# Signalling TensorE's edge-stage jobs by a drain instruction instead of by the last matmul

**Profiler page.** The page is one execution under the profiler, slowest core; times in us unless marked ns, Lnnn a source line. Parts: engine busy times, 40 slices in busy tenths (PEclk is TensorE's granted clock), DMA queues, the critical chain, the costliest instruction groups (busy, mean ns, idle before and its releaser), DMA issues.

```text
span 652.5 us, 7929 instructions
## 1 busy us (share of the span) xinstructions
PE 503.3 (77%) x2460; PEld 355.8 (55%) x2460; DVE 394.0 (60%) x888; ACT 248.0 (38%) x425; POOL 301.7 (46%) x328
## 2 busy tenths in 40 slices
PE   4999779999998988999914426684829858378976
PEld 3544359988788837998811101353315526055666
DVE  8999948677278493115625618274816658274565
ACT  7767511121852155110243315261314444314335
POOL 8999655010022037600047757765745766561000
PEclk9999989999999997999966677776858968697989
DMA  7600000000003000007578979998978999750004
GB/s 270 214 1 2 0 4 0 0 1 2 0 1 131 0 1 3 0 0 282 218 287 311 375 228 370 353 353 324 378 237 310 371 325 378 223 155 29 1 2 157
DMA packets 35606, 102.67 MB, mean 157 GB/s; under 512 B 6635, under 2 KB 7277, under 8 KB 35562
## 3 DMA queue, kind: packets, MB, share of 16 engines
q1 hardware_dynamic: 22150, 58.51, 24.3%
q0 software_dynamic: 13344, 43.53, 19.6%
q10 hardware_dynamic: 68, 0.09, 0.0%
HBM read 96.99 MB, written 5.12 MB: 156 GB/s over the span
## 4 chain that ended last, share of the span: by engine, by line
PE 43%; DVE 19%; another core or an unknown queue 11%; issue 10%; ACT 7%; DVEq 3%; POOL 3%; DMA 3%; SPq 0%; ACTq 0%
PE ps L1165 18%; PE ps L1190 9%; PE ps L1288 4%; DVE hot_code L777 4%; DVE ea L985 4%; PE ps L1309 3%; PE ps L1320 3%; POOL xg L486 3%; DVE counts L788 3%; DMA xg<-x_dram,srcT_i 2%; DVEq L993 2%; ACT countsT L579 2%; ACT ea L645 1%; DVE x3T L1000 1%
## 5 line engine op out<-in xcount | busy, mean ns | idle before, releaser
L486 POOL DMA_INDIRECT xg<-x_dram,srcT_i x168 | 169.5, 1009 | 148.3 <-DMA x_dram<-xn 61.2
L1288 PE MATMUL ps<-ea,hot_w 128*32 128x512 f32 x336 | 89.3, 694 | 64.6 <-issue 35.6
L985 DVE TENSOR_TENSOR ea<-ea,xg 128x512 f32<-128x512 f32 x168 | 106.5, 686 | 19.5 <-DMA xg<-x_dram,srcT_i 9.8
L645 ACT ACTIVATE ea<-ea 128x2048 f32<-128x2048 f32 x41 | 78.3, 1911 | 60.1 <-DVE ea L985 40.2
L1000 DVE TENSOR_TENSOR x3T<-x3T,ps 128x128 f32 x84 | 24.2, 288 | 94.3 <-remote 58.2
L1288 PEld LDWEIGHTS ps<-ea,hot_w 128*32 128x32 f32 x336 | 16.9, 119 | 113.8 <-issue 78.3
L423 POOL TENSOR_SCALAR hot_lo<-iota_n,src_loT 128x128 bf16<-128x128 f16 x105 | 67.4, 660 | 2.9 <-PE ps L1120 1.9
L1309 PE MATMUL ps<-x3T,w_s 128*128 128x180 f32 (+4 forms) x224 | 46.3, 368 | 10.0 <-issue 5.7
L1309 PEld LDWEIGHTS ps<-x3T,w_s 128*128 128x128 f32 x224 | 41.1, 223 | 19.3 <-issue 11.2
L777 DVE TENSOR_SCALAR hot_code<-iota_c,codeT 128x380 bf16<-128x380 f16 x168 | 49.3, 353 | 1.6 <-DVE flag L758 0.7
L1165 PE MATMUL ps<-counts,xs_hi 128*128 x120 | 44.3, 369 | 3.1 <-issue 3.0
(11 more groups left out here) (171 smaller groups left out, 924.5 us busy)
## 6 DMA issues: line engine op xcount, KB each, us to landing
ea<-in_edge_attr_dram SPq DMA_DIRECT2D x41, 1024.0 KB
w_s<-in_L_gnn_W_dram SPq DMA_DIRECT2D x5, 1024.0 KB, 9.0
xg<-x_dram,srcT_i POOLq DMA_INDIRECT x168
xn<-in_x_dram SPq DMA_DIRECT2D x3, 768.0 KB, 8.6
x_dram<-xn SPq DMA_DIRECT2D x9, 256.0 KB
out_dram<-xn SPq DMA_DIRECT2D x9, 256.0 KB
w_s<-in_L_gnn_W_dram SPq DMA_DIRECT2D x2, 512.0 KB, 10.3
b_b<-in_L_gnn_b_dram SPq DMA_DIRECT2D x3, 256.0 KB, 9.5
```

The costliest lines, as they stand in the source:

```text
L486: pool.indirect_dma_start(out=xg[0:n, slot, r, :], out_offset=None, in_=x3_dram[:, :], in_offset=bass.IndirectOffsetOnAxis(ap=srcT_i[0:n, ...
L645: act.activation(ea[s][:, :, :], ea[s][:, :, :], ACT.Relu).then_inc(relu_done, 1)
L985: dve.tensor_tensor(ea[s][0:n, r, :], ea[s][0:n, r, :], xg[0:n, slot, r, :], ALU.add).then_inc(add_done, 1)
L1288: ins = pe.matmul(ps[at_w:at_w + EW, 4 + g // 2 % 2, :], hot_w[:, g % RING, 2 * b + r, :], ea[g % RING][:, 2 * b + r, :], start=(r == 0), ...
```

**Old kernel.**

| what | value |
|---|---|
| time, median of 3 runs | 655.45 us (651.58 to 657.54) |
| the profiled execution's own time | 654.24 us |
| its span in the profile | 652.5 us |
| mean granted TensorE clock | 0.893 |
| PE busy (matmuls) | 503.3 us, 77% |
| DVE busy | 394.0 us, 60% |
| POOL busy | 301.7 us, 46% |
| ACT busy | 248.0 us, 38% |
| DMA | 102.67 MB, mean 157 GB/s |

**Computes.**

```python
def _L3_gnn_ref(x, edge_index, edge_attr, W1, b1, W2, b2, gamma, beta):
    src, dst = (edge_index[0], edge_index[1])
    msg = jax.nn.relu(x[src] + edge_attr)
    agg = jax.ops.segment_sum(msg, dst, num_segments=x.shape[0])
    h = x + agg
    h = jax.nn.relu(h @ W1 + b1) @ W2 + b2
    h = x + h
    mean = h.mean(axis=0)
    var = h.var(axis=0)
    h = (h - mean) * jax.lax.rsqrt(var + BN_EPS) * gamma + beta
    return h

    x = _layernorm(x + _L0_gnn_ref(x, edge_index, ...), axis=-1)
    x = _layernorm(x + _L1_gnn_ref(x, edge_index, ...), axis=-1)
    x = _layernorm(x + _L2_gnn_ref(x, L2_gnn_W, L2_gnn_b, src, dst), axis=-1)
    x = _layernorm(x + _L3_gnn_ref(x, edge_index, edge_attr_512, ...), axis=-1)
```

**Patch.** Each of the four jobs of the edge stage on PE raised its semaphore by its last matmul or transpose. Now a drain instruction stands behind the job and raises it. The order of the jobs, the waits and the matmuls are as before.

```diff
@@ scatter
                 for r in range(2):
                     for b in range(NB):
                         at_w = EW * (g % 2 * NB + b)
-                        ins = pe.matmul(ps[at_w:at_w + EW, 4 + g // 2 % 2, :], hot_w[:, g % RING, 2 * b + r, :], ea[g % RING][:, 2 * b + r, :],
+                        pe.matmul(ps[at_w:at_w + EW, 4 + g // 2 % 2, :], hot_w[:, g % RING, 2 * b + r, :], ea[g % RING][:, 2 * b + r, :],
                                         start=(r == 0), stop=(r == 1))
-                ins.then_inc(scat_done, 1)
+                pe.drain().then_inc(scat_done, 1)
@@ turn
                 for cc in range(KC):
-                    ins = pe.transpose(ps[:, 6 + m % 2, P * cc:P * cc + P], zn[:, m % 2, P * cc:P * cc + P], ident[:, :])
-                ins.then_inc(turn_done, 1)
+                    pe.transpose(ps[:, 6 + m % 2, P * cc:P * cc + P], zn[:, m % 2, P * cc:P * cc + P], ident[:, :])
+                pe.drain().then_inc(turn_done, 1)
@@ pre_chunk
-                    ins = pe.matmul(ps[:, 2 + f % 2, 0:n1 - n0], w31_s[:, k, P * f:P * f + P], x3T[:, k, n0:n1],
+                    pe.matmul(ps[:, 2 + f % 2, 0:n1 - n0], w31_s[:, k, P * f:P * f + P], x3T[:, k, n0:n1],
                                     start=(k == 0), stop=(k == KC - 1))
-                ins.then_inc(pre_done, 1)
+                pe.drain().then_inc(pre_done, 1)
@@ out_chunk
-                    ins = pe.matmul(ps[:, cc % 2, 0:n], w32_s[:, k, P * cc:P * cc + P], h1[:, k, 0:n],
+                    pe.matmul(ps[:, cc % 2, 0:n], w32_s[:, k, P * cc:P * cc + P], h1[:, k, 0:n],
                                     start=(k == 0), stop=(k == KC - 1))
-                ins.then_inc(h2_done, 1)
+                pe.drain().then_inc(h2_done, 1)
```

**Outcome.** Change in run time: +5.2%.

The kernel with the drains takes 689.59 us, the median of 10 runs (681.46 to 694.26); the kernel before takes 656.64 us, the median of 10 runs (646.43 to 667.65). The ratio is 1.0521, with a 95% interval of 1.0445 to 1.0597: slower by about 33 us.

What follows compares the result with a forecast made beforehand. The prediction took transfers to bound the edge stage up to about 585 us and PE's job chain from 587 us; 30 jobs x 0.19 us = 5.7 us more gave 661 us, range 655.5 to 669 us.

Steps and rivals of the forecast that it cites:

- Lost overlap, and not later signals: Between PE jobs: the next weight load can't run under earlier matmuls, 0.116 us; the drain's lateness as signal is included.
- The price of one drain: Behind each PE job on the path: exposed weight load, drain itself and restart, 0.12 to 0.31 us.
- the likely value: Per drain on the path, 0.19 us was taken within the estimate of 0.12 to 0.31 us.
- the prediction's way to the other side: Late PE jobs: queue hides a 0.05 us drain, leaving 1.5 us; within 1% had chance 0.50.
- the 30 jobs of the forecast: From 587 us to the second layer's end, some 30 chained PE jobs pay 0.19 us each, 5.7 us.
- Which jobs pay: Edge stage: only jobs behind the last gathers pay, 5.7 us; transfers pace it up to about 585 us.
- rings of buffers nine groups deep: Up to about 585 us, nine-group buffer rings make a slightly later PE cost little.
- 89 earlier jobs: Before 587 us, the drains behind these PE jobs count for nearly nothing.
- The forecast's cut: At 587 us, behind the last gathers: 89 jobs before it nearly free, some 30 after it pay.
- a half-idle engine to have room: Between 510 and 530 us PE works less than half the time, so its lateness costs little.

**Why the prediction was wrong.**

The direction was right and the time was not: 661 us were forecast (655.5 to 669), and 689.59 us were measured.

The main cause: a drain makes PE empty itself behind each of 119 jobs, so that the next job's wait instruction and first weight load no longer run under the matmuls before. That costs about 0.29 us a job, measured in the last 28 jobs, and it is paid by all 119 jobs, also by the 91 that run while rows are being gathered. 119 x 0.29 = 34.5 us, where 33 us were lost.

- **Lost overlap, and not later signals.** This step held. With a drain behind the matmul that raises the signal, the kernel took 688.76 us, as with the drain raising it. The Trainium skill, "TensorE: Matmul & The Clock Gate", under "Step-by-step: what each phase is for", says the sequencer does not wait for a matmul's wavefront to leave the array, and that the next tile's weights load while the current matmul runs. The traces agree: the last chunk's jobs were unbroken runs of 32 matmul records in each of the two layers, with the weight loads in one run beside them, and with drains 0.23 us of idle time stands ahead of each job of the second layer.

- **The price of one drain.** Forecast were 0.12 to 0.31 us, with 0.19 as the likely value. The last 28 jobs, where nothing is transferred, took 34.0 us before and 42.1 us after, and (42.1 - 34.0) / 28 = 0.29 us. The likely value had the exposed weight load at 0.116 us. That is the step from one load to the next in a run of loads that overlap; one load by itself lasts 0.19 us, and the wait instruction, 0.05 us, and the emptying come on top. With a second drain behind each job, which finds PE empty, that second one took 13 ns and added 0.07 us of idle time. So the instruction alone costs about what the prediction's way to the other side gave a whole drain, 0.05 us; the emptying and the lost overlap, which that way left out, make up the rest. The likely value was a third too small. With the 30 jobs of the forecast it is an error of 3 us only.

- **Which jobs pay: the step that failed.** The prediction took the transfers to pace the stretch up to about 585 us, because the DMA share read 0.99 between 510 and 530 us, counted on rings of buffers nine groups deep, and concluded that 89 earlier jobs "count for nearly nothing". They paid in full. With drains in the first 91 jobs alone the kernel took 681.11 us, 1.046 times the time before; with drains in the last 28 alone 666.77 us. (The forecast's cut lies two jobs earlier.) Nine groups deep is the ring of edge features; the gathered rows have slots for three groups (`XRING = 3`), and there GpSimd waited. And with the loads of edge features left out behind the first nine groups, which took 34 MB away and brought the DMA share to 0.49 in the stretch from 500 to 560 us, the old kernel was no faster (ratio 1.0014, 0.9938 to 1.0091). DVE, too, waited for gathered rows to land for 9.8 us in all. A busy DMA was no limit here.

- **What paces the stretch instead.** GpSimd issues 168 gathers, and it does so from the start of the stage until PE's last 28 jobs. Before, that was 169.5 us busy, 44.8 us of issue and 42.2 us of waits for DVE's additions, which free its three groups of slots: 256.5 us. After, it is 169.0 + 43.6 + 76.5 = 289.1 us, 32.6 us more, of the 34.5 us by which the profiled span grew. (A part of what the last 28 jobs pay lies in it: the last gather ends at 589.7 us before and at 621.3 us after, and these jobs start at 594.2 and 620.5 us.) DVE adds in a fixed order with what it takes from PE, so it stands when PE is late. This chain is read from the waits; no run gave the gathers more slots. After, the waits read (engine, line, releaser: us in total, times, longest us; L1290, L1299 and L1311 are the drains of the scatter, the turn and the first layer):

```profile
POOL xg L486 <- DVE ea L985: 76.5, 24, 12.5
DVE x3T L1000 <- PEq L1299: 98.4, 12, 15.6
ACT h L663 <- PEq L1311: 60.3, 14, 13.7
ACT zn L655 <- PEq L1290: 60.3, 8, 22.8
```

- **PE's idle time was no slack.** From its first scatter to the last 28 jobs, a stretch of 246.2 us before and 273.9 us after, PE stood for 77.7 us before, in 12 pieces of over 2 us, and the prediction took a half-idle engine to have room. After, the long pieces came to 84.9 us, so in these two executions they swallowed nothing, and the short ones grew from 0.4 to 25.9 us, which is nearly the 27.7 us by which the stretch grew. (The jobs' own time fell by 5.0 us, and the long pieces grew by 7.2 us.) Behind a long piece the others waited for the jobs that had piled up: from 514 to 524 us PE was busy for 8.86 us of 10 and GpSimd for 1.15 us. What lengthened these jobs lengthened the kernel.

- **What stays open.** DVE's place for a pair's additions is not the link by itself: with these additions one group later, the kernel with drains took 697.37 us and the one without 654.22 to 670.92 us, neither clearly faster than without that edit (689.59 and 656.64 us). ACT and DVE wait for all four kinds of job, and which link would have to give way for slack to appear wasn't found. With the lighter traffic the drains cost 31 us by the ratios and 25.7 us by the medians of all executions, so a few of the 33 us may depend on traffic; the intervals don't tell.

**What to carry to other kernels.**

Let the last matmul of a job raise its signal. A drain behind each job costs PE the overlap with the next job's waits and weight load, 0.29 us each here, and in this ring of engines with short jobs it was paid every time. Before a stretch is called bound by transfers, and delays in it free, look at what the issuing engine waits for: here 42.2 us of waits of the gathers for DVE were the sign that the ring had little slack, and a DMA share of 0.99 in one piece of it didn't say the opposite. To be sure, leave out bytes and see if the time falls.

**What the runs showed of the hardware that was not expected.**

By the timeline PE stands for up to 13.3 us between two jobs while gathers are issued and under way, and in part of these stands the job before isn't through, though its matmuls are dispatched and should be over. The drain makes it visible, since it lasts until PE is through. The drain of the scatters by its line in the trace after (duration ns min/median/max), and then, for one such stand, the timelines of GpSimd and of PE:

```profile
L1290 PEldq DRAIN  x42: 1693/1913/16522, 346.6 to 643.0; - x42
```

```profile
477.86 0.95 POOL L486 DMA_INDIRECT xg<-x_dram,srcT_i  x1 [0.30 <-issue]
479.11 0.94 POOL L486 DMA_INDIRECT xg<-x_dram,srcT_i  x1 [0.30 <-issue]
480.36 0.94 POOL L486 DMA_INDIRECT xg<-x_dram,srcT_i  x1 [0.30 <-issue]
```

```profile
474.08 1.91 PE L1288 MATMUL ps<-ea,hot_w 128*32 128x512 f32 x8 [2.43 <-issue]
485.38 1.09 PE L1298 MATMUL ps<-ident,zn 128*128 128x128 f32 x4 [9.40 <-issue]
```

The scatter that starts at 474.08 us should be over at 475.99, and the next job, which waits for nothing but older work, starts at 485.38. The drain of that scatter starts at 474.1 us and takes 11.080 us, to 485.2 us. The median drain of a scatter is 1.913 us, the length of the job, and the longest is 16.522 us. The Trainium skill, "Perfetto Trace Analysis", under "Tensor Engine Instruction (MATMUL, LD_WEIGHTS)", says that the end which the profile gives for a matmul is an estimate from the instruction's size and a delay of SBUF. The trace agrees: the drain's end here is 9 us behind it. The idle pieces of over 2 us kept a total of 73 to 92 us in all ten kernels, with a third of all bytes left out too, so the bytes of the edge features aren't their cause. What holds PE in them wasn't tried.
